# A vision layer with differential attention: head outputs read at the start of VectorE's slot, split writes in pairs and in another row order

## The diff under test

In VectorE's slot, `take_y` moves from behind the reduction, the coefficients, the multiply-add and the transposed weights' copy to the front. In the scratch, the four copies of a row's parts now lie side by side (`HS, 4, S` where it was `4, HS, S`), so that one DMA writes a part's two copies from a source broadcast: two writes of 512 KB for each group of queries or keys where there were four of 256 KB. The heads' loads read the same number of bytes in the new row order, for queries and keys alike. For the first image, the four groups of split writes from `j = 4` on move from the prologue into slots 1, 2, 5 and 6, and so the fourth head's loads (slot 4) come ahead of the last two.

```diff
-    head_dram = nc.dram_tensor("head_scratch", [2, 2, NG, HG, 2, 4, HS, S], F32, kind="Internal").ap()
+    head_dram = nc.dram_tensor("head_scratch", [2, 2, NG, HG, 2, HS, 4, S], F32, kind="Internal").ap()
...
-                for c in range(4):
-                    part = c // 2 if qk == 0 else c % 2
-                    sp.dma_start(head_dram[b % 2, qk, g, :, :, c, :, :].rearrange("j m d n -> (j m) d n"),
-                                 (qs, ks)[qk][:, part, g, 0:S].bitcast(F32)).then_inc(split_out[min(g, 1)], 16)
+                split = head_dram[b % 2, qk, g].rearrange("j m d c n -> (j m d) c n")
+                for part in range(2):
+                    cols = slice(2 * part, 2 * part + 2) if qk == 0 else slice(part, 4, 2)
+                    sp.dma_start(split[:, cols, :],
+                                 (qs, ks)[qk][:, part, g, 0:S].bitcast(F32).unsqueeze(1).to_broadcast([P, 2, S])
+                                 ).then_inc(split_out[min(g, 1)], 16)
...
             def head_load(n):
                 b, g, j = n // H, n % H // HG, n % HG
-                sp.wait_ge(split_out[min(g, 1)], 128 * (b + 1) if g == 0 else 64 * splits[1])
+                sp.wait_ge(split_out[min(g, 1)], 64 * (b + 1) if g == 0 else 32 * splits[1])
...
-                                 head_dram[b % 2, 0, g, j, m].rearrange("c d n -> (c d) n")
+                                 head_dram[b % 2, 0, g, j, m].rearrange("d c n -> (d c) n")
...
-                             head_dram[b % 2, 1, g, j].rearrange("m c d n -> (m c d) n")).then_inc(head_in[n % QB], 16)
+                             head_dram[b % 2, 1, g, j].rearrange("m d c n -> (m d c) n")).then_inc(head_in[n % QB], 16)
...
-            for j in range(2 * NG):
+            for j in range(2):
                 split_store(0, j)
-                splits[j > 1] += 1
-                if j == 1:
-                    for n in range(QB):
-                        head_load(n)
+                splits[0] += 1
+            for n in range(QB):
+                head_load(n)
+            for j in range(2, 4):
+                split_store(0, j)
+                splits[1] += 1
...
                 if sl % NQ == 0 and QB <= n < B * H:
                     head_load(n)
+                if sl in (1, 2, 5, 6):
+                    split_store(0, 4 + (1, 2, 5, 6).index(sl))
+                    splits[1] += 1
...
-                    wait(act, split_out[min(g, 1)], t * (128 if g == 0 else 128 * (NG - 1)))
+                    wait(act, split_out[min(g, 1)], t * (64 if g == 0 else 64 * (NG - 1)))
...
             for sl in range(END):
+                c = sl - L_Y
+                if 0 <= c < B * SLOTS and c % NQ == NQ - 1:
+                    take_y(c // NQ)
                 if sl < B * SLOTS:
                     n, i = divmod(sl, NQ)
                     dve.wait_ge(s_ps, sl + 1)
...
-                c = sl - L_Y
-                if 0 <= c < B * SLOTS and c % NQ == NQ - 1:
-                    take_y(c // NQ)
```

## What the kernel has to compute

```python
gate = relu(einsum('bsd,ed->bse', x, W0)); up = einsum('bsd,ed->bse', x, W1)
h = concat([cls_tok, einsum('bse,de->bsd', gate * up, Wo)], axis=1)        # 4 x 513 x 256
n = layernorm(h)
q1, q2, k1, k2 = (n @ W for W in (Wq1, Wq2, Wk1, Wk2))                     # 16 heads of 16
v = n @ Wv                                                                  # 16 heads of 32
a1 = softmax(causal(q1 @ k1.T / 4)); a2 = softmax(causal(q2 @ k2.T / 4))
y = (a1 - lam * a2) @ v                                                     # per head
h = h + (layernorm_per_head(y) * (1 - lambda_init)) @ Wc
f = layernorm(h)
# routing: 64 experts in 8 groups, 4 groups, 8 experts for each token, sigmoid weights
out = h + sum_e combine[:, e] * (relu2(f @ up_w[e]) @ down_w[e]) + relu2(f @ sh_up) @ sh_down
```

## Where the time went without the edit

| What | Before |
|---|---|
| median of 3 runs | 1538.07 us (1536.55 to 1540.09) |
| profiled execution | 1532.54 us, span 1531.0 us |
| granted TensorE clock, whole span | 0.795 |
| TensorE busy | 1194.0 us (78%) |
| VectorE, ScalarE, GpSimd busy | 882.6, 689.8, 422.7 us |
| scores of the attention loop (line 948) | 85.8 to 899.2 us |
| TensorE busy in the 100 us from 150, 250, 350, 450, 550, 650 us | 92.96, 90.26, 94.66, 92.33, 93.09, 91.16 us |
| granted clock in the same six stretches | 0.78, 0.88, 0.83, 0.80, 0.90, 0.74 |
| granted clock from 800 to 830, 830 to 860, 860 to 900 us | 0.67, 0.50, 0.50 |

### One profiled run, no edit

The page is one execution under the profiler, slowest core; times in us unless marked ns, Lnnn a source line. Parts: engine busy times, 40 slices in busy tenths (PEclk is TensorE's granted clock), DMA queues, the critical chain, the costliest instruction groups (busy, mean ns, idle before and its releaser), DMA issues. The chain is left out here.

```text
span 1531.0 us, 22549 instructions
## 1 busy us (share of the span) xinstructions
PE 1194.0 (78%) x6152; PEld 925.8 (60%) x6152; DVE 882.6 (58%) x2471; ACT 689.8 (45%) x2007; POOL 422.7 (28%) x436
## 2 busy tenths in 40 slices
PE   6885989899998999998999984754252599977881
PEld 5564755687666777657776773532132477766760
DVE  3343676666766567765666652888701244456667
ACT  2153445445454454454454431333132377756660
POOL 0000120110111011200111011177775366655551
PEclk9896689699778699795676556587676799999896
DMA  9156325643345524265111104722224755666545
GB/s 220 59 193 207 99 86 171 220 140 103 96 145 169 157 70 134 68 186 193 42 56 42 42 1 144 236 104 106 106 109 159 225 165 177 184 214 213 176 144 197
DMA packets 158828, 212.76 MB, mean 139 GB/s; under 512 B 33658, under 2 KB 113153, under 8 KB 156686
## 3 DMA queue, kind: packets, MB, share of 16 engines
q1 hardware_dynamic: 140810, 174.87, 37.3%
q0 software_dynamic: 15616, 34.72, 6.2%
q10 hardware_dynamic: 2312, 2.10, 0.4%
HBM read 110.34 MB, written 109.62 MB: 144 GB/s over the span
## 5 line engine op out<-in xcount | busy, mean ns | idle before, releaser
L528 ACT ACTIVATE pr<-ps,negm 128x128 f32<-128x128 f32 (+3 forms) x512 | 265.2, 524 | 384.5 <-DVE negm L751 384.3
L751 DVE TENSOR_REDUCE negm<-ps 128x2 f32<-128x256 f32 (+3 forms) x256 | 210.4, 822 | 203.0 <-PE ps L950 202.1
L975 PEld LDWEIGHTS ps<-v,att_t 128*128 128x128 f32 x1280 | 215.3, 244 | 72.8 <-issue 71.7
L975 PE MATMUL ps<-v,att_t 128*128 128x32 f32 x1280 | 215.3, 307 | 53.2 <-DVE yraw L689 53.2
L948 PE MATMUL ps<-k,q 128*128 128x128 f32 (+3 forms) x512 | 216.2, 480 | 18.9 <-DMA k<-head_scratch 15.1
L1249 POOL DMA_INDIRECT y_rows<-x2t x192 | 189.8, 989 | 142.7 <-ACT x2t L1323 73.2
L413 POOL TENSOR_TENSOR ysq<-y 128x512 f32<-128x512 f32 (+1 forms) x20 | 20.8, 1039 | 706.5 <-DVE y L707 706.5
L1242 POOL DMA_INDIRECT x_pages<-wres,slot x136 | 132.1, 971 | 66.2 <-issue 36.5
L1314 ACT COPY hsh<-wres 128x512 f32 x192 | 118.8, 619 | 61.5 <-issue 55.0
L960 PE MATMUL ps<-ident,pr 128*128 128x128 f32 x640 | 144.0, 333 | 0.0
L1730 PE MATMUL ps<-hsh,hid 128*128 128x256 f32 x384 | 130.0, 422 | 16.5 <-DVE hid L1576 12.4
(11 more groups left out here) (265 smaller groups left out, 1803.9 us busy)
## 6 DMA issues: line engine op xcount, KB each, us to landing
x_pages<-empty_row SPq DMA_DIRECT2D x48, 544.0 KB, 4.6
x2t<-x_pages SPq DMA_DIRECT2D x192, 128.5 KB
head_scratch<-qs SPq DMA_DIRECT2D x64, 256.0 KB
head_scratch<-ks SPq DMA_DIRECT2D x64, 256.0 KB
q<-head_scratch SPq DMA_DIRECT2D x128, 128.0 KB, 2.9
k<-head_scratch SPq DMA_DIRECT2D x64, 256.0 KB, 3.3
xraw<-in_x_dram SPq DMA_DIRECT2D x4, 2048.0 KB, 11.1
wres<-in_L_ffn_up_w_dram SPq DMA_DIRECT2D x8, 1024.0 KB, 12.2
```

The lines of the kernel that those rows point to most:

```text
L528: e = nc.scalar.activation(pr[:, n % 2, m, po[i]:po[i] + nk], score_view(i)[:, m, :], ACT.Exp, bias=negm[:, n % 2, i, m:m + 1], accum_out= ...
L751: nc.vector.tensor_reduce(negm[:, n % 2, i, :], score_view(i), AX_X, ALU.max, negate=True).then_inc(max_sb, 1)
L975: last = nc.tensor.matmul(ps[:, YB, VD * i:VD * (i + 1)], att_t[:, po[i] + P * j:po[i] + P * (j + 1)], v[:, b % 2, j, VD * n:VD * (n + 1)] ...
```

## Timing with the edit

The kernel now needs 6.7% less time.

The changed kernel took 1434.0 us (median of 4 runs, 1427.93 to 1441.45) against 1537.31 us for the kernel before on the same chip (4 runs): a ratio of 0.9335, with a 95% interval of 0.9281 to 0.9389. The profiled execution took 1441.45 us with a span of 1439.7 us and a mean granted TensorE clock of 0.831, where it was 0.795.

A forecast was written before the change was run, and what follows sets the result against it. TensorE was taken to set the attention loop's pace, with VectorE and ScalarE mostly waiting for it. Gains of 42 and 9 us made 1538 - 51 = 1487; 3 us for the clock gave 1490 us, range 1474 to 1515.

The forecast's parts named there:

- The wait for the head outputs: At a head's first value product in the attention loop: reading outputs first removes 42 us of 48.5 us TensorE waits.
- the 15.1 us wait for the fourth head's keys: At the first image's start: loads ahead of two write groups go about 10 us earlier, counted as 9 us gained.
- One reading: In the timeline near 300 us: the previous head's outputs were complete before that slot's scores began, while VectorE sat idle.
- The clock: TensorE's granted clock may be a little lower when the engine rests less: 3 us added.
- strongest way to slower: Granted clock settles near 0.74 throughout the denser loop: about 50 us back, near 1545 us; chance of slower 0.05.
- The split writes: Six groups of writes ahead of the fourth head's key loads: each group takes about 5 us per megabyte.
- half as many writes as such: In the scratch's split writes: the bytes stay, so no gain is expected from halving the number of writes.
- The earlier order of the first image's loads: Two write groups now follow the fourth head's loads, which can go about 10 us earlier; 9 us counted.

## Review

### Why the prediction was right in its direction and wrong in its size

The main cause is the early read of the head outputs. It took away TensorE's 53 us of waits for VectorE, and with these pauses gone the granted clock rose; the row order of the scratch added the speed of the writes, without which the faster loop waited for its head loads. The read moved alone made 1537.78 us into 1478.22, the row order alone into 1518.41, and the two together gave 1432.54, as the whole change did (1434.0). So on top of the row order the early read was worth 86 us.

- **The wait for the head outputs: right in its mechanism, too generous in its size.** The prediction had the read end under the scores at no cost, and counted 42 us of the 48.5 us between 60 and 860 us; with 9 us of the 15.1 us wait for the fourth head's keys that made 51 us of idle time. Over the whole span the wait for the outputs fell from 53.2 to 0.9 us and the one for the keys went, 67.4 us in all, but TensorE's idle time fell by 37.1 us only. About 30 us came back at other hand-overs (9.3 us of it for the copy of the transposed weights), where the prediction allowed some 12. One reading was slightly off: in the stretch it looked at, the previous head's last products ended at 299.2 us by the trace, when the scores had begun at 299.0, and so were not complete before them. In the changed kernel the read waits for these products in 22 of 64 heads, 25.3 us in all.

- **The clock: wrong in sign, and the largest miss.** The prediction added 3 us, as a TensorE that rests less might be granted a lower clock, and its strongest way to slower rested on the same thought. The opposite holds here. With the waits gone, the granted clock over the loop rose from 0.79 to 0.87, which is more time at the higher of the two levels, 2.4 GHz, and the same 6152 products took 1139.8 us instead of 1194.0: 54.2 us. The read is what raised it: moved alone it brought the busy time to 1137.0 us, while the row order alone left it at 1193.4. That pauses are a reason is shown by a kernel in which the read stayed late and four useless transposes a head filled part of each pause: its own products took 26.2 us less than before, the added ones and the wait that was left took no less than the old wait, and it was 23 us faster. The other half of the 54 us is not shown to come from the pauses: in the fourth image filling them left the clock at 0.63, where the early read alone gave 0.75. The Trainium skill, page "TensorE: Matmul & The Clock Gate", section "A second HAM failure mode: psum-queue depth-cycling", tells of a similar case in another kernel: brief idle times between groups of products, with PSUM banks used in turn, make the clock swing between its two levels, and throughput is lost by it. The trace agrees in this: waits of about 1.2 us for one PSUM bank (53.2 us in 46 of them), and a clock of 0.79 over the loop with them and 0.87 without.

- **The split writes: wrong in the step that each group takes about 5 us per megabyte, and goes on doing so as the bytes stay.** It was right that half as many writes as such would bring nothing: with the old number of writes and the new row order the time was the same. But the row order itself doubled their rate, from 200 GB/s at a DMA share of 0.5 to 390 GB/s at 0.9. The Trainium skill, page "DMA: Bandwidth & Descriptors", section "Why a DMA increments its semaphore by 16 and not by 1", says that a DMA is split over the largest number of engines, up to 16, that divides the slowest dimension on both sides. In the old order the scratch side of a write was 8 blocks of 16 adjoining rows, which by that rule makes an estimated 8 engines; in the new one it is 128 separate rows, which makes 16. The trace agrees, with the doubled share; it does not count the engines of a write. The earlier order of the first image's loads, for which the prediction counted its 9 us, was not the lever: in the kernel with the row order alone, which keeps the old order of writes and loads, the 15.1 us wait went as well. The row order alone gained 19.4 us.

- **A wait that the prediction did not see, since it added the two parts.** With the read moved alone, the loop ran into the old writes of the next image: three new waits for head loads, 23.6 us. The read alone gains 59.6 us and the scratch changes alone 20.2, and together 103, so 23 us belong to neither part. With both parts the three waits are gone, and their size fits the 23 us.

In sum, the 42 us for the read were 59.6 when it was moved alone, with 23.6 us of new waits already against it; the 9 us for the scratch were 19.4 to 20.2, and 23 more once the loop was faster; the faster products paid 54 of the 91 us by which the span fell, where the clock was to cost 3.

### What to carry to other kernels

Short, regular pauses of a busy TensorE can cost more than their own time, as the 23 us gained by filling them show: look at the granted clock beside the waits, over equal work and not only over equal time, and at products that last longer in one run than in another. Look at the DMA share while a single kind of transfer runs: here a share that stood at one half was the sign that the shape of one side, and not the bytes, set the rate, and another row order mended it. When the main loop gets faster, ask which transfers had been just fast enough; two parts of a change can gain more together than the sum of both.

### What the runs showed of the hardware that was not expected

Filling a pause with useless work made a kernel faster: with 256 transposes more it took 1514.85 instead of 1537.78 us. And the same 256 KB writes of 128 rows of 2 KB ran at 200 or at 390 GB/s, with the distance of the rows in DRAM as the only difference: side by side in blocks of 16, or 8 KB apart.
